# A four-stage block on one core: the try at both ends, with the last network's first product in high and low halves and its norm folded into weights and bias

### What is the reference?

```python
DECAY = 0.9                      # x, ctx: (32, 64, 128)
def stage0(q, k, v):             # q = layernorm(x), k = v = ctx
    r[t] = DECAY * r[t-1] + k[t] * v[t]          # along the tokens
    return q * r
def stage1(x):                   # soft mixture of 8 experts, 64 slots each
    xn, sn = rmsnorm(x, norm_gamma), rmsnorm(slot_embeds, slot_norm_gamma)
    logits = einsum('bnd,esd->bnes', xn, sn)
    dispatch = softmax(logits, axis=tokens)
    combine = softmax(logits, axis=all 512 slots)
    slots = einsum('bnd,bnes->besd', xn, dispatch)
    eo = gelu(slots @ w1[e] + b1) @ w2[e] + b2   # 128 -> 512 -> 128
    return einsum('bmd,bnm->bnd', eo, combine)
def stage2(q, k, v):             # attention, 16 heads of 8
    qk = einsum('bhqd,bhkd->bhqk', Q, K); scores = qk / sqrt(8)
    feats = [mean(scores), mean(max(scores)), mean(var(softmax(scores)))]
    log_t = clip(small_network(feats), -2.303, 2.303)   # 3 -> 64 -> 64 -> 1, gelu
    return softmax(qk / (2 * exp(log_t))) @ V @ Wo.T + bo
def stage3(x):                   # last network, 128 -> 512 -> 128, norm and residual of its own
    h = (x - mean) * rsqrt(var + 1e-5) * ln_gamma + ln_beta
    y = silu(h @ ((fc1_q - 128) * fc1_scales) + fc1_bias)
    return x + 0.5 * (y @ ((fc2_q - 128) * fc2_scales) + fc2_bias)
x = x + stage0(layernorm(x), ctx, ctx)
x = x + stage1(layernorm(x))
x = x + stage2(layernorm(x), ctx, ctx)
x = x + stage3(layernorm(x))
```

### What does the change do?

The first product of the last network is made of high and low halves: `fc1` becomes `fc1_hi` and `fc1_lo`, already multiplied by `ln_gamma`; `ln_beta` goes through the weights into the bias `fc1_b`; the transposed activations are copied by ScalarE into a high half, and VectorE subtracts it for the low half. For the last group this product is made chunk by chunk into four banks, each with its own semaphore, the second product runs over the chunks with two outputs side by side, and result and store are done by tile. For the last group GpSimd adds halves of the squared exponentials (`e2`) before VectorE sums them. The power for the last network's norm comes in two parts. In the first routing the second slot weights go ahead of the second row weights on ScalarE, the slots of the first tile wait for one of the two copies only, and VectorE's two row maxima are parted. `keep_clock` is called at new places at both ends and with other counts at the old ones. The routing logits begin once the high half is there. The order of the 32 pieces is another, and every row of `STEPS_AT` is; ScalarE's is shown. Two small input tiles move into the space of `Dm`.

```diff
 ORDER = [("first", 0), ("first", 1), ("first", 2), ("first", 3), ("first", 4), ("first", 5), ("first", 6), ("second", 0, 0),
-         ("first", 7), ("first", 8), ("second", 0, 1), ("second", 0, 2), ("second", 0, 3), ("first", 9), ("first", 10), ("second", 1, 0),
-         ("second", 1, 1), ("second", 1, 2), ("second", 1, 3), ("first", 11), ("first", 12), ("second", 2, 0), ("second", 2, 1), ("second", 2, 2),
+         ("second", 0, 1), ("second", 0, 2), ("second", 0, 3), ("first", 7), ("first", 8), ("second", 1, 0), ("second", 1, 1), ("second", 1, 2),
+         ("second", 1, 3), ("first", 9), ("first", 10), ("first", 11), ("first", 12), ("second", 2, 0), ("second", 2, 1), ("second", 2, 2),
          ("second", 2, 3), ("first", 13), ("first", 14), ("first", 15), ("second", 3, 0), ("second", 3, 1), ("second", 3, 2), ("second", 3, 3)]
...
-    "act": {"attend": (1, 2, 4, 10, 12, 19, 19, 20, 22, 22, 24, 28, 32), "feed": (6, 6), "turn": (1,),
...
-            "first_route": (0, 8, 8, 10, 11, 12, 24, 24, 24, 30), "first_consts": (0, 7), "split_first": (11, 11),
...
+    "act": {"attend": (1, 3, 4, 15, 16, 19, 20, 21, 24, 24, 24, 27, 32), "feed": (3, 4, 4), "turn": (1,),
...
+            "first_route": (4, 13, 16, 16, 16, 25, 26, 26, 32, 32), "first_consts": (4, 4), "split_first": (20, 21),
...
+        def chunk_bank(g, c):
+
+            if last(g):
+                return (hid[0][:, :], hid[1][:, :], ra[0], ra[1])[c][:, 0:TOK]
+            return feed_banks(g)[c // 2][:, TOK * (c % 2):TOK * (c % 2) + TOK]
+
+        last_z = [pair[:, 0:128], mix[:, 0:128]]
+
...
             def feed(g):
-                sp.wait_ge(s["res_ready"], nth(g, 1, 2))
-                sp.dma_start(group(out_groups, g), res[:, :, :]).then_inc(s["out_done"], 16)
+                if last(g):
+                    sp.wait_ge(s["res0_ready"], 1)
+                    sp.dma_start(group(out_groups, g)[:, 0, :], res[:, 0, :]).then_inc(s["out_done"], 16)
+                    sp.wait_ge(s["res_ready"], nth(g, 1, 2))
+                    sp.dma_start(group(out_groups, g)[:, 1, :], res[:, 1, :]).then_inc(s["out_done"], 16)
+                else:
+                    sp.wait_ge(s["res_ready"], nth(g, 1, 2))
+                    sp.dma_start(group(out_groups, g), res[:, :, :]).then_inc(s["out_done"], 16)
                 yield
             all_iterations(sp, "sp", experts, {"feed": feed, "route": route})
-            sp.wait_ge(s["out_done"], 16 * (GROUPS + 1))
+            sp.wait_ge(s["out_done"], 16 * (GROUPS + 2))
...
                 yield
+                if last(g):
+                    for j in range(T):
+                        pool.wait_ge(s["e2_ready"], nth(g, T, j + 1))
+                        folded = slice(0, H if j == 0 else H // 2)
+                        pool.tensor_tensor(e2[:, j, folded, 0:S // 2], e2[:, j, folded, 0:S // 2], e2[:, j, folded, S // 2:S], ALU.add).then_inc(s["e2_folded"], 1)
+                yield
                 if before(g):
                     pool.wait_ge(s["x3_ready"], nth(g, 1, 0))
                 pool.wait_ge(s["x2_ready"], nth(g, 1, 1))
                 pool.tensor_tensor(x2b[:, :, :], x2[:, :, :], bo_all[:, :].unsqueeze(1).to_broadcast([128, T, D]), ALU.add).then_inc(s["x2b_ready"], 1)
                 yield
-                pool.wait_ge(s["f_pow_asked"], nth(g, 1, 1))
-                pool.tensor_tensor(f_pow[:, :], f_pow_in[:, :], power[:, :], ALU.pow).then_inc(s["f_pow_ready"], 1)
+                for k in range(T):
+                    half = slice(T, 2 * T) if k == 0 else slice(0, T)
+                    pool.wait_ge(s["f_pow_asked"], nth(g, T, k + 1))
+                    pool.tensor_tensor(f_pow[:, half], f_pow_in[:, half], power[:, half], ALU.pow).then_inc(s["f_pow_ready"], 1)
                 yield
...
                 pe.transpose(mix[:, 0:MH], m2_rows[:, :, :].rearrange("p a m -> p (a m)"), ident[0:MH, 0:MH]).then_inc(s["w_up"], 1)
+                yield
+                pe.wait_ge(s["fc1_ready"], 1)
+                for c in range(HC):
+                    ins = pe.matmul(mix[:, c:c + 1], fc1_raw[:, 128 * c:128 * c + 128], vecs[:, C_LB:C_LB + 1], start=True, stop=True)
+                ins.then_inc(s["fc1_b_up"], 1)
                 yield
...
                     slots = slice(128 * c, 128 * c + 128)
-                    ins = product(at[c // 2][:, TOK * (c % 2):TOK * (c % 2) + TOK], (snT_hi[:, slots], snT_lo[:, slots]),
-                                  (xnT_hi[:, :], xnT_lo[:, :]))
+                    o = at[c // 2][:, TOK * (c % 2):TOK * (c % 2) + TOK]
+                    pe.matmul(o, snT_hi[:, slots], xnT_hi[:, :], start=True, stop=False)
+                    pe.matmul(o, snT_lo[:, slots], xnT_hi[:, :], start=False, stop=False)
+                    if c == 0:
+                        pe.wait_ge(s["xnT_lo_ready"], nth(g, 1, 1))
+                    ins = pe.matmul(o, snT_hi[:, slots], xnT_lo[:, :], start=False, stop=True)
                     if c % 2:
...
                 for q in range(2):
+                    if not before(g):
+                        keep_clock((4, 2)[q], hid[0])
                     pe.wait_ge(s["DT_ready"], nth(g, 2, q + 1))
...
                     if j == 0:
+                        if not before(g):
+                            keep_clock(1, hid[0])
                         pe.wait_ge(s["D_dve"], nth(g, 1, 1))
+                    if j == (0 if before(g) else 1):
                         pe.wait_ge(s["D_act"], nth(g, 1, 1))
-                    elif before(g):
+                    if j == 1 and before(g):
                         pe.wait_ge(s["h_ready"], nth(g, FIRSTS, 0))
                     for par in range(2):
                         p = slice(64 * par, 64 * par + 64)
                         pe.matmul(slot_banks(g, j)[par], xn[p, j, :], Dw[p, j, :], start=True, stop=True).then_inc(s["slots_up"], 1)
+                    if j == 1 and not before(g):
+                        keep_clock(4, pair)
                     yield
...
                 yield
+                if last(g):
+                    keep_clock(3, pair)
                 pe.wait_ge(s["y2_ready"], nth(g, 1, 1))
                 pe.wait_ge(s["KT_ready"], nth(g, 1, 1))
                 transposes(mix, y2, "y2T_up")
                 yield
+                if last(g):
+                    keep_clock(1, pair)
                 pe.wait_ge(s["y2T_ready"], nth(g, 1, 1))
...
                     if j == 0 and last(g):
-                        keep_clock(2, pair)
+                        keep_clock(1, pair)
                     if j == 0:
...
                     keep_clock(6, pair)
+                    pe.wait_ge(s["Dm1_ready"], nth(g, 1, 1))
+                    keep_clock(4, pair)
+                    pe.wait_ge(s["e2_ready"], nth(g, T, 2))
+                    keep_clock(4, pair)
                 pe.wait_ge(s["mean_ready"], nth(g, 1, 1))
...
                 if last(g):
-                    keep_clock(6, pair)
+                    keep_clock(2, pair)
                 pe.wait_ge(s["h3_ready"], nth(g, 1, 1))
...
                 yield
-                pe.wait_ge(s["h3T_ready"], nth(g, 1, 1))
+                pe.wait_ge(s["h3T_lo_ready"], nth(g, 1, 1))
                 for c in range(HC):
-                    ins = pe.matmul((b0, b1)[c // 2][:, TOK * (c % 2):TOK * (c % 2) + TOK], fc1[:, 128 * c:128 * c + 128], h3T[:, :],
-                                    start=True, stop=True)
-                    if c % 2:
+                    k = slice(128 * c, 128 * c + 128)
+                    ins = product(chunk_bank(g, c), (fc1_hi[:, k], fc1_lo[:, k]), (h3T_hi[:, :], h3T_lo[:, :]))
+                    if last(g):
+                        ins.then_inc(s["last_u_up"], 1)
+                    elif c % 2:
                         ins.then_inc(s["u_up"], 1)
                 yield
-                pe.wait_ge(s["u_ready"], nth(g, T, T))
-                if ended(g):
-                    pe.wait_ge(s["eo_ready"], nth(GROUPS, EP, 0))
+                if last(g):
+                    for c in range(HC):
+                        pe.wait_ge(s["last_u_ready"], c + 1)
+                        for j in range(T):
+                            ins = pe.matmul(last_z[j], uT[:, c, 128 * j:128 * j + 128], fc2[:, c, :], start=(c == 0), stop=(c == HC - 1))
+                            if j == 0 and c == HC - 1:
+                                ins.then_inc(s["z_up"], 1)
                 else:
-                    pe.wait_ge(s["QT_ready"], nth(g + 1, 1, 1))
-                for j in range(T):
-                    for c in range(HC):
-                        ins = pe.matmul(bz[:, 128 * j:128 * j + 128], uT[:, c, 128 * j:128 * j + 128], fc2[:, c, :],
-                                        start=(c == 0), stop=(c == HC - 1))
+                    pe.wait_ge(s["u_ready"], nth(g, T, T))
+                    if ended(g):
+                        pe.wait_ge(s["eo_ready"], nth(GROUPS, EP, 0))
+                    else:
```

(128 more changed lines are left out.)

### Where does the old version spend its time?

One profiled execution on the slowest core, in us unless ns is written; L12 is line 12 of the kernel. 1 busy time (PEld: TensorE's weight loads), 2 busy tenths in 40 slices (PEclk: granted clock), 3 DMA queues, 4 the chain that ended last, 5 costly groups with the idle time before them and its releaser, 6 DMA issues.

```text
span 458.6 us, 12258 instructions
## 1 busy us (share of the span) xinstructions
PE 426.1 (93%) x4876; PEld 364.2 (79%) x4876; DVE 356.2 (78%) x887; ACT 311.2 (68%) x589; POOL 57.3 (12%) x100
## 2 busy tenths in 40 slices
PE   5579999999999999999999999999999999887396
PEld 3369888888989897989888798989798888783285
DVE  5756958987988888987898798887897778548652
ACT  3476648784987759693978578784969398723551
POOL 4002003000310032001400041002300130000012
PEclk9779999999999999999999999999999999998699
DMA  3960000000000000100000000000000000000000
GB/s 109 325 170 25 1 1 1 25 1 1 2 25 13 3 0 0 34 0 0 0 23 11 0 0 23 11 0 2 2 12 3 1 1 1 14 3 0 0 1 23
DMA packets 15361, 10.00 MB, mean 22 GB/s; under 512 B 1078, under 2 KB 13920, under 8 KB 15328
## 3 DMA queue, kind: packets, MB, share of 16 engines
q1 hardware_dynamic: 15328, 9.53, 7.1%
HBM read 8.48 MB, written 1.05 MB: 21 GB/s over the span
## 4 chain that ended last, share of the span: by engine, by line
PE 84%; DVE 7%; ACT 2%; SPq 2%; DMA 2%; issue 2%; POOL 1%; ACTq 0%; POOLq 0%; DVEq 0%
PE pair L598 24%; PE hid L527 7%; PE hid L528 6%; PE hid L529 6%; PE at L708 4%; PE mix L748 3%; PE at L742 3%; PE at L797 3%; PE mix L570 2%; PE mix L809 2%; PE pair L534 2%; PE ra L641 2%; DMA w<-in_L_ffn_w 2%; PE ra L653 2%; PE ra L662 2%
## 5 line engine op out<-in xcount | busy, mean ns | idle before, releaser
L853 ACT ACTIVATE hT<-hid,vecs 128x256 f32<-128x256 f32 x256 | 103.3, 474 | 56.8 <-PE hid L529 55.2
L598 PE MATMUL pair<-w,hT 128*64 128x128 f32 x2048 | 125.1, 275 | 1.2 <-ACT hT L853 1.2
L598 PEld LDWEIGHTS pair<-w,hT 128*64 128x64 f32 x2048 | 110.6, 137 | 18.6 <-issue 14.7
L527 PE MATMUL hid<-slotsT_hi,w_hi 128*128 128x256 f32 x256 | 80.9, 316 | 2.3 <-DVE slotsT_lo L1139 2.3
L528 PE MATMUL hid<-slotsT_lo,w_hi 128*128 128x256 f32 x256 | 72.2, 282 | 0.0
L529 PE MATMUL hid<-slotsT_hi,w_lo 128*128 128x256 f32 x256 | 72.2, 282 | 0.0
L527 PEld LDWEIGHTS hid<-slotsT_hi,w_hi 128*128 128x128 f32 x256 | 48.6, 190 | 11.6 <-issue 10.0
L528 PEld LDWEIGHTS hid<-slotsT_lo,w_hi 128*128 128x128 f32 x256 | 48.8, 190 | 0.3
L529 PEld LDWEIGHTS hid<-slotsT_hi,w_lo 128*128 128x128 f32 x256 | 48.5, 189 | 0.0
L497 POOL TENSOR_TENSOR f_pow<-f_pow_in,power 128x4 f32<-128x4 f32 x8 | 8.1, 1017 | 261.5 <-DVE f_pow_in L1254 261.5
L1065 DVE TENSOR_TENSOR eo<-pair,b_all 128x512 f32<-128x512 f32 x32 | 21.9, 685 | 16.5 <-PE pair L598 16.5
(11 more groups left out here) (235 smaller groups left out, 852.3 us busy)
## 6 DMA issues: line engine op xcount, KB each, us to landing
exps<-in_L_ffn_w SPq DMA_DIRECT2D x4, 512.0 KB, 6.8
w<-in_L_ffn_w SPq DMA_DIRECT2D x4, 512.0 KB, 7.8
ctx_in<-in_ctx SPq DMA_DIRECT2D x8, 128.0 KB, 2.2
x_in<-in_x SPq DMA_DIRECT2D x8, 128.0 KB, 2.2
out<-res SPq DMA_DIRECT2D x8, 128.0 KB, 1.9
KM<-in_L_ffn_fc_q SPq DMA_DIRECT2D x2, 256.0 KB, 4.1
KM<-in_L_ffn_fc_scales SPq DMA_DIRECT2D x2, 256.0 KB, 4.9
Dm<-in_L_ffn_slot_embeds SPq DMA_DIRECT2D x1, 256.0 KB, 2.9
```

Source lines behind the costliest of these rows:

```text
L527: pe.matmul(out, lhsT[0], rhs[0], start=True, stop=False)
L598: ins = pe.matmul(pair[64 * k:64 * k + 64, 128 * b:128 * b + 128], hT[:, p, k, c, 64 * b:64 * b + 64], w2[:, 2 * p + k, c, :], start=(c == ...
L853: ins = act.activation(hT[:, e // 2, e % 2, c, :], hid[half][:, TOK * (c % 2):TOK * (c % 2) + TOK], ACT.Gelu, bias=vecs[:, C_B1 + HC * e + ...
```

### How long did it take before?

| | |
|---|---|
| time, median of 3 | 460.47 us (460.36 to 460.7) |
| profiled execution | 460.53 us, span 458.6 us, mean granted TensorE clock 0.974 |
| TensorE products busy | 426.1 us, 93% of the span |
| TensorE weight loads busy | 364.2 us, 79% |
| VectorE busy | 356.2 us, 78% |
| ScalarE busy | 311.2 us, 68% |
| GpSimd busy | 57.3 us, 12% |
| chain that ended last | TensorE 84% of the span, VectorE 7%, ScalarE 2% |

### Faster or slower?

Run time went down by 1.3%.

The changed kernel takes 454.31 us (454.11 to 454.98, 3 runs) against 460.47: a ratio of 0.9868, 95% interval 0.9849 to 0.9887, so it is 6.2 us faster. Its profiled execution spans 452.0 us against 458.6. The forecast of 449.5 us, range 446 to 454, had the direction right and nearly twice the measured gain.

A forecast was written before the change was run, and what follows sets the result against it. TensorE was taken to bound the repeated groups, dependent chains at half clock both ends. Middle 2.5 to 3, start 2 to 2.5 and end 6.7 us sum to 11 to 12, less one: 449.5 us, range 446 to 454.

The forecast's parts named there:

- 2.5 to 3 us of gain: Middle, groups whose TensorE is full: cheaper product in halves and one restart fewer save 2.5 to 3 us in all.
- The product in halves saves 0.3 to 0.4 us a group: Last network's first product: 1.92 us as fp32 becomes twelve products of halves at 0.12 us, 1.4 or 1.5 us.
- called the copy hidden: Middle: the ScalarE copy added for the product in halves is hidden; no cost was counted for it.
- took off one microsecond for all new waits: Whole kernel: one us off the sum of 11 to 12 where new clock-keeping or a new wait shows.
- The regrouped pieces drop one restart: Repeated groups: regrouping drops one 0.31 us restart of a high-half product, saving 0.2 us per group.
- The rival: Four first pieces in a row, Gelu waits over 1 us in eight groups, clock falls: 462 us; slower by over 0.2%, 0.03.
- The start: First slots: first tile waits for VectorE's copy alone, second copy precedes second row weights, clock kept: 2 to 2.5 us.
- The end: After the last group: scores, folded squares, full clock, less clock-keeping and products by chunk save some 6.7 us together.
- the clock-keeping ahead of the turned probabilities: End: 4.78 us of clock-keeping ended 1.3 us after ScalarE's exponentials could have been turned; 1.3 us saved.

### Why was the prediction wrong?

**The main cause.** The change gained 10.2 us at its two ends, close to the forecast, and lost 3.6 us in the seven periods between, where 2.5 to 3 us of gain had been forecast. The loss is a collision of VectorE and GpSimd. In each group GpSimd adds up the last network's residual while VectorE makes eight masked copies of the keys, and these take 3.36 us in place of 2.19; behind them stands the low half that the last network's product waits for, and TensorE, which was full, waits 0.53 us in each of five repeated groups and 1.2 us in the last. With GpSimd's adds moved away from the copies and nothing else altered, the copies took 2.19 us, the wait was gone, a repeated period fell from 50.77 to 50.23 us and the kernel from 453.81 to 452.09; in the last period the adds still met the copies there. With the low half made ahead of the copies, so that nothing waits behind them and most of the collision goes, in the last period as well, the seven periods took 344.5 us in place of 348.6 and the kernel 449.62 us, 0.9772 of the kernel before, where the changed one took 0.9868: some 4 us. So the collision explains the loss. It doesn't explain the missing gain: without it the middle was only 0.4 us shorter than before, where 2.5 to 3 had been forecast.

The Trainium skill, on its page "SBUF — State Buffer" in the section "SBUF: two separate sides", says that VectorE and GpSimd share a pair of ports as an exclusive lock: a GpSimd instruction, or a VectorE one that is in a two-port mode or has two inputs in SBUF, holds it for the whole instruction if it starts first, and the other is blocked. The trace agrees in shape: the two copies held up longest ended 0.15 and 0.16 us behind the end of the add beside them. No run here shows whether the copies, which have one tensor input, were in a two-port mode. And where GpSimd lost, it lost to more than one instruction: its add of 0.78 us began 0.17 us after the first copy, took 2.60 and ended 0.58 us behind the eighth.

**The middle, where the forecast failed.**
- *The product in halves saves 0.3 to 0.4 us a group.* The products did cost that little: 1.61 us with the restart and 1.41 without, against 1.93. But put alone into the kernel before, the product brought 0.06 us a group, as 0.20 us came back as a wait ahead of the first scores, and in the changed kernel it took 1.95 us in its place, for it waits 0.53. The step that failed is to take the difference of two durations as the gain: the inputs in halves need a copy on ScalarE and a subtraction on VectorE. The forecast called the copy hidden, said nothing of when VectorE would come to the subtraction, and took off one microsecond for all new waits, where this one alone cost 4.
- *The regrouped pieces drop one restart*, the 0.31 us that a full-width product adds behind half-width ones in place of 0.12. They add two. Counting only where second pieces are followed by first ones left out what stands between. The last network's product used to follow a second piece and bore a restart; now it follows a first piece, and five first pieces in a group follow half-width products where three did. First pieces went from 11.94 to 12.43 us a period.
- *Not seen:* the transposes of the second tile's probabilities now wait for a turned copy, 0.31 us a period net, while the products and transposes of the slots gain 0.24. With the old order and the rest of the change the seven periods took 344.2 us, with the new one and the low half in time 344.5, and the kernel before 344.9: the new order itself was worth nothing there.
- *The rival,* four first pieces in a row that wait for the Gelus by over a microsecond a group, did not come: that wait was 1.2 us in all over the repeated groups.

**The start, forecast at 2 to 2.5 us.** The experts' first product came 2.57 us earlier. ScalarE's copy of the slot weights now follows one row weight, 0.67 us, and the slots are formed at full clock, where the clock had been 0.50. Without the new clock-keeping 1.1 us of it was lost again, so over half is the order of the steps. Another 1.6 us came in the first group's pieces, of which nothing was forecast: there, from 28 to 31 us, the clock had been 0.50 (eight transposes took 1.71 us that now take 0.87) and is 1.00, with the new clock-keeping or that of before.

**The end, forecast at 6.7 us.** It was 6.06 us in one profile and 6.75 in a second one of the same kernel, the difference being one fall of the clock. The term that was too large is the clock-keeping ahead of the turned probabilities: it was to end 1.3 us earlier relative to ScalarE's exponentials, but took 4.47 us at half clock in the first profile, in place of 4.78, and was still what the transposes waited for, 0.9 us behind the exponentials; in the second the exponentials were. That 1.0 us was missing and the total still came close is in part luck: nothing had been forecast for the stretch ahead of the first scores, which gained 0.8 us, nor for the product in halves of the group before the last, which gained 0.3. Clock-keeping seems the larger part of this gain, as with that of before the last stretch took 44.6 us and not 40.6; but with nothing changed except the product in halves it took 44.2 in place of 46.6, of which 2.1 us was the clock, so how much the new clock-keeping gives is not settled by one profile of each.

In sum, the ends gave 10.2 us where about 9 were forecast, and the middle was over 6 us off, against the one microsecond that had been taken off for surprises: a gain of 6.2 us where 11 was forecast.

### What carries over to other kernels?

Where the bounding engine is full, ask of each new input when its maker gets to it: a product that is cheaper by 0.3 us and placed 1 us earlier is lost if the instruction ahead of its input on another engine can stretch. Elementwise work of GpSimd beside a run of VectorE instructions can hold up VectorE (here by about 0.5 us for an add of 0.75), so an off-path add belongs where VectorE is idle or waits. And judge a change that touches several stretches by the length of each stretch: here a faster total hid a middle that had become slower.

### What did the runs show of the hardware?

- VectorE's copies of 128x256 fp32 elements, 0.34 us alone, took 0.83 and 0.89 beside GpSimd's adds of 128x256. Which engine gives way was the same in every repeated group of a trace and in two traces of one kernel, but not in two kernels with the same orders there: in one VectorE lost 1.17 us a group, in the other GpSimd lost 1.8 and the copies took 2.19. The adds started 0.16 and 0.17 us after the first copy. With the product in halves alone in the old order VectorE lost in the five repeated groups and GpSimd in the last one (an add of 2.62 us). What decides it stays open. It was worth 4 us over the seven periods, where nothing had been edited.
- A full-width product of 128x128 weights with 256 columns, in halves, adds 0.31 us where it follows half-width ones (128x64 weights) and 0.12 in a row of its kind.
- The granted clock at the end fell to 0.57 over 4 us in one profile of the changed kernel and stayed at 1.00 in another, and that alone moved the last stretch by 0.7 us.
